# Two stacked graph-attention layers on eight cores: eighteen identity products at the head of TensorE's program in place of ten

## The chip, the cores and the metric

The kernel runs on one Trainium2 chip, with the same program on all 8 cores and eight of the 64 graphs on each. A core has five engines that run side by side: TensorE (in the rows PE, and PEld for its weight loads), VectorE (DVE), ScalarE (ACT), GpSimd (POOL) and SyncE (SP), which here only issues DMA transfers. The metric is the device time of the slowest core in microseconds; less is better. The eight cores share no data.

## The reference, cut to what matters

For each of 64 graphs of 128 nodes with 384 features, a first layer does masked attention with 6 heads, a second one does graph attention with 12 heads, a gate and a skip; each ends in a residual and a layer norm.

```python
q = _heads(seq_inputs @ Wq + bq)
k = _heads(seq_inputs @ Wk + bk)
v = _heads(seq_inputs @ Wv + bv)
scores = jnp.einsum('bhqd,bhkd->bhqk', q, k) / np.sqrt(HEAD_SIZE)
bias = jnp.where(graph_mask, 0.0, NEG)[:, None]
probs = jax.nn.softmax(scores + bias, axis=-1)
ctx = jnp.einsum('bhqk,bhkd->bhqd', probs, v)
...
x = _layernorm(x + _L0_gnn_ref(x, ..., adj), axis=-1)
x = _layernorm(x + _L1_gnn_ref(x, adj, ...), axis=-1)
```

## The kernel before, in words

All work of a core is written out by hand: `ORDERS` holds, for TensorE, ScalarE, VectorE and GpSimd, the list of steps in the order in which that engine runs them, and `run` walks through the list. Semaphores alone tie the engines together. The numbers behind a step of TensorE are the PSUM banks that it writes.

The weights and the transposed activations come in as float32 and are split in two parts: ScalarE writes the high part (`whi` L646 for a weight, `xhi` L659 for a graph's activations) and VectorE or GpSimd the low part (`wlo` L847, `xlo` L376). A projection (`project`, L472) is three products of such parts for each of three 128-row blocks, so nine products in all. A step `qk` is one such group of nine, 256 columns wide: it makes 128 columns of Q or K for two graphs. Steps `qk` 0 to 5 are the first two graphs' Q and K; each waits for its own weight piece (`s_wlo`) and for the two graphs' low parts (`s_xlo[0]`). `qk` 6 is the first of the next two graphs and waits for their low parts (`s_xlo[1]`), the second of which GpSimd makes. ScalarE copies each finished group out of PSUM with its bias (`qkout`, L681). Steps `s` 0 and 1 (L514) are the scores of the first two graphs and wait until all six groups are copied.

The inputs of this head come over SP's queue in a fixed order: weight piece 0 of Q and K, activations of graphs 0 and 1, weight piece 1, the mask, weight piece 2, activations of graphs 2 and 3 (`x_in`), and so on; none of these waits for TensorE. ScalarE's list stands so that `xhi` 2, which needs the second load of `x_in`, comes before `whi` 4 and 5, which are the high parts of the third weight piece.

Ahead of all this TensorE's list has ten steps `warm` (L482). Each is one product of the identity with itself into bank 7, in float32, and nothing reads the result. The trace has two records for each. They wait for the identity alone, which GpSimd makes.

Of the kernel before, what the change touches and what calls it, by code (L numbers as in the profile page):

```python
# [62 lines left out]
ORDERS = {  # L63
    "PE": [
        ("warm", 0, 7), ("warm", 1, 7), ("warm", 2, 7), ("warm", 3, 7), ("warm", 4, 7), ("warm", 5, 7),
        ("warm", 6, 7), ("warm", 7, 7), ("warm", 8, 7), ("warm", 9, 7), ("qk", 0, 0), ("qk", 1, 1), ("qk", 2, 2),
# [1177 lines left out]
```

## Time and profile before

| | |
|---|---|
| median of three runs | 159.99 us |
| the three runs | 159.47, 159.99, 163.6 us |
| the profiled execution: its time, and the span of its slowest core | 159.99 us, 158.5 us |
| spans of the eight cores | 156.4 to 158.5 us |
| TensorE busy in the span | 134.8 us (85%) |
| VectorE, ScalarE, GpSimd busy | 111.2, 95.3, 86.8 us |
| HBM read, written | 7.95 MB, 1.57 MB |

The span runs from the first to the last instruction of a core; what lies around it in the execution's time is 159.99 - 158.5 = 1.49 us. All times in the rows count from the span's start. PEclk is the granted share of TensorE's clock: 1.00 is 2.4 GHz and 0.50 is 1.2 GHz. Each core has records of its own, so a row says which core it is of; without that, it is core 3, the slowest.

### The profile page before, as it was taken

How to read it: one execution, taken by the hardware profiler on the slowest of the kernel's cores; microseconds unless marked ns; L12 is line 12 of the kernel's file. 1: busy time of each engine (PE TensorE's matmuls, PEld its weight loads, DVE VectorE, ACT ScalarE, POOL GpSimd, SP SyncE). 2: the span in 40 equal slices, each digit the busy share in tenths (PEclk: the TensorE clock that was granted, in tenths of full speed). 3: DMA queues.
4: the chain of work that ended last, by engine and by line, in shares of the span. 5: the costliest groups of instructions: out<-in, count | busy, mean ns of one | idle time of the engine just before them, and what ended most of it. 6: DMA issues, size and time to landing. Idle time of an engine off the chain costs nothing.

```text
span 158.5 us, 4087 instructions; the slowest of 8 cores (156.4 to 158.5 us)
## 1 busy us (share of the span) xinstructions
PE 134.8 (85%) x1252; PEld 123.2 (78%) x1252; DVE 111.2 (70%) x271; ACT 95.3 (60%) x284; POOL 86.8 (55%) x122
## 2 busy tenths in 40 slices
PE   5669999999999999999999998998899995966300
PEld 5569999989999799998889896987777874945100
DVE  0073577008775097069998899899999999979581
ACT  3456667866699716974579554866473857531430
POOL 2004103842488986985273499865865969352161
PEclk9999998889999999999999999999999999697855
DMA  4999999400000000000000000010001010100112
GB/s 128 232 315 244 335 309 308 141 0 6 0 0 0 6 0 0 6 0 0 0 4 2 0 6 0 4 50 0 4 4 50 4 52 0 52 4 0 48 50 100
DMA packets 4052, 9.77 MB, mean 62 GB/s; under 512 B 448, under 2 KB 1984, under 8 KB 4032
## 3 DMA queue, kind: packets, MB, share of 16 engines
q1 hardware_dynamic: 4032, 9.52, 19.4%
q8 instruction: 10, 0.16, 0.5%
q14 instruction: 10, 0.08, 0.2%
HBM read 7.95 MB, written 1.57 MB: 60 GB/s over the span
## 4 chain that ended last, share of the span: by engine, by line
PE 49%; DVE 18%; issue 11%; ACT 11%; POOL 4%; DMA 4%; DVEq 1%; POOLq 0%; SPq 0%; ACTq 0%
PE banks L472 33%; DVE weights L975 6%; ACT probs L692 6%; DMA x_in<-xt 4%; PE banks L537 3%; PE banks L524 3%; PE banks L514 3%; PE banks L615 2%; PE banks L620 2%; POOL prod L1142 1%; DVE mix L1019 1%; DVE neg_max L897 1%; DVE sum L1035 1%; DVE sum L918 1%; PE banks L598 1%
## 5 line engine op out<-in xcount | busy, mean ns | idle before, releaser
L975 DVE SCALAR_TENSOR_TENSOR weights<-banks,pqw,clip 128x128 f32<-128x128 f32 x96 | 26.2, 340 | 1.5 <-PE banks L598 1.5
L692 ACT ACTIVATE probs<-masked,neg_max 128x128 f32<-128x128 f32 x48 | 18.7, 393 | 8.3 <-DVE neg_max L897 8.2
L1128 POOL TENSOR_TENSOR probs<-probs,rden 128x768 f32<-128x768 f32 x8 | 11.8, 1470 | 18.6 <-DVE rden L904 18.0
L472 PE MATMUL banks<-xT,w_q 128*128 128x256 f32 x108 | 16.8, 307 | 2.9 <-DVE xT L376 2.9
L472 PEld LDWEIGHTS banks<-xT,w_q 128*128 128x128 f32 x108 | 15.7, 214 | 3.4 <-issue 3.4
L1142 POOL TENSOR_TENSOR prod<-th,const 128x768 f32<-128x768 f32 x8 | 15.0, 1879 | 3.0 <-ACT th L735 2.9
L472 PE MATMUL banks<-xT,w_k 128*128 128x256 f32 x108 | 16.4, 301 | 0.0
L472 PE MATMUL banks<-w_h,x1T 128*128 128x384 f32 x72 | 14.4, 344 | 1.0 <-DVE x1T L840 1.0
L472 PEld LDWEIGHTS banks<-xT,w_k 128*128 128x128 f32 x108 | 15.2, 208 | 0.0
L472 PE MATMUL banks<-w_g,x1T 128*128 128x384 f32 x72 | 15.1, 359 | 0.0
L472 PE MATMUL banks<-w_v,xT 128*128 128x384 f32 x72 | 14.7, 353 | 0.0
L472 PE MATMUL banks<-w_f,cT 128*128 128x384 f32 x72 | 14.3, 342 | 0.5 <-DVE cT L840 0.3
L1164 POOL TENSOR_TENSOR w_rows<-qwT,own_head 96x512 fp32r<-96x512 f32 x8 | 9.0, 1127 | 9.9 <-ACT qwT L796 9.9
L472 PEld LDWEIGHTS banks<-w_g,x1T 128*128 128x128 f32 x72 | 13.9, 205 | 0.0
L376 POOL TENSOR_TENSOR xT<-x_in,xT 128x384 fp32r<-128x384 f32 x6 | 5.5, 916 | 15.3 <-ACT xT L659 15.3
L472 PEld LDWEIGHTS banks<-w_h,x1T 128*128 128x128 f32 x72 | 12.2, 188 | 1.7 <-issue 1.7
L472 PEld LDWEIGHTS banks<-w_v,xT 128*128 128x128 f32 x72 | 12.9, 197 | 0.2
L472 PEld LDWEIGHTS banks<-w_f,cT 128*128 128x128 f32 x72 | 12.3, 188 | 0.9 <-issue 0.9
L840 DVE TENSOR_TENSOR cT<-banks,cT 128x384 fp32r<-128x384 f32 x8 | 4.4, 546 | 11.9 <-ACT cT L711 11.9
L615 PE MATMUL banks<-weights,h 128*32 128x128 f32 x192 | 10.6, 295 | 1.6 <-DVE weights L975 1.6
L1075 POOL TENSOR_TENSOR rstd<-ve,minus_half 128x1 f32<-128x1 f32 x16 | 10.6, 661 | 2.3
L620 PE MATMUL banks<-weights,one_hot 128*32 128x128 f32 x192 | 10.5, 291 | 0.0
(110 smaller groups left out, 316.2 us busy)
## 6 DMA issues: line engine op xcount, KB each, us to landing
x_res<-xn SPq DMA_DIRECT2D x4, 384.0 KB, 9.1
y<-x_res SPq DMA_DIRECT2D x8, 192.0 KB, 1.9
weights<-wqk SPq DMA_DIRECT2D x3, 384.0 KB, 6.6
x_in<-xt SPq DMA_DIRECT2D x3, 384.0 KB, 8.0
w_stage<-wts SPq DMA_DIRECT2D x2, 576.0 KB, 9.7
weights<-wts SPq DMA_DIRECT2D x2, 576.0 KB, 6.2
const<-cst SPq DMA_DIRECT2D x1, 592.0 KB, 9.1
x_in<-xt SPq DMA_DIRECT2D x1, 387.0 KB, 5.6
```

The costliest lines, as they stand in the source:

```text
L376: eng.tensor_tensor(xT[:, t, LO, :, cols], xT_in[:, t, :, cols], xT[:, t, HI, :, cols].bitcast(F32), ALU.subtract).then_inc(s_xlo[k // GRO ...
L472: last = te.matmul(dst, left(a, kt), right(b, kt), start=(kt + n == 0 and not begun), stop=(kt == KT - 1 and n == 2))
L514: last = te.matmul(banks[:, own[b], j * P:(j + 1) * P], head(qT, j, b, k), head(kT, j, b, k), start=True, stop=True)
L524: last = te.transpose(dst[:, j * P:(j + 1) * P], probs0[:, g % 2, b, j * P:(j + 1) * P], ident[:])
L615: te.matmul(dst[t * HD1:(t + 1) * HD1, r * P:(r + 1) * P], h[:, k % H_PLACES, n * HD1:(n + 1) * HD1], weights[:, k % 2, n, :], start=(r == ...
L620: last = te.matmul(dst[t * HD1:(t + 1) * HD1, D:D + P], one_hot[:, r, :], weights[:, k % 2, n, :], start=False, stop=(r == THIRDS - 1))
L692: last = act.activation(probs0[:, k % 2, b, j * P:(j + 1) * P], masked[:, k % 2, n, :], ACT.Exp, bias=neg_max[:, k % 2, n:n + 1], accum_ou ...
L975: last = dve.scalar_tensor_tensor(out=weights[:, g % 2, n, :], in0=src[:, i * P:(i + 1) * P], scalar=pqw[:, g % 2, 0, n:n + 1], in1=clip[: ...
L1075: pool.tensor_tensor(rstd, ve, minus_half[:], ALU.pow).then_inc(made_rstd, 1)
L1128: pool.tensor_tensor(probs, probs, per_head(rden0[:], P), ALU.mult).then_inc(s_norm, 1)
L1142: pool.tensor_tensor(prod[:, :, :, 0:HD1], th[:].rearrange("p (h e) -> p h e", h=H1).unsqueeze(1).broadcast_to([P, 2, H1, HD1]), w_sd.rear ...
L1164: pool.tensor_tensor(w_rows[:, k % 2], over_heads(qwT[:, k % 2, 1, :].bitcast(F32), QUARTER), per_head(own_head[:], P), ALU.mult).then_inc ...
```

## The change

The list of TensorE gets eight further steps `warm`, numbers 10 to 17, right behind the ten that stand there. They too write bank 7, and nothing reads them.

```diff
         ("warm", 0, 7), ("warm", 1, 7), ("warm", 2, 7), ("warm", 3, 7), ("warm", 4, 7), ("warm", 5, 7),
-        ("warm", 6, 7), ("warm", 7, 7), ("warm", 8, 7), ("warm", 9, 7), ("qk", 0, 0), ("qk", 1, 1), ("qk", 2, 2),
+        ("warm", 6, 7), ("warm", 7, 7), ("warm", 8, 7), ("warm", 9, 7), ("warm", 10, 7), ("warm", 11, 7), ("warm", 12, 7), ("warm", 13, 7), ("warm", 14, 7), ("warm", 15, 7), ("warm", 16, 7), ("warm", 17, 7), ("qk", 0, 0), ("qk", 1, 1), ("qk", 2, 2),
         ("qk", 3, 3), ("qk", 4, 4), ("qk", 5, 5), ("qk", 6, 6), ("s", 0, 0, 1), ("s", 1, 2, 3), ("v", 0, 7),
```

On TensorE, at the very start of its program, the identity products (L482) stand ahead of the first groups of Q and K (L472), which are the steps `qk` 0 and 1:

```order
 L439 UNCONDITIONAL_BRANCH
-L482 MATMUL banks<-ident 128x128 x10
+L482 MATMUL banks<-ident 128x128 x18
 L472 MATMUL banks<-xT,w_q 128x256 x9
 L472 MATMUL banks<-xT,w_k 128x256 x9
```

Eight products more stand ahead of the same first group. All 173 rows of TensorE's order are otherwise as they were, and the rows of the other four engines are the same.

On TensorE, what follows in the changed program from the identity products to the first scores (L514) and to V (L472 with w_v):

```order
L482 MATMUL banks<-ident 128x128 x18
L472 MATMUL banks<-xT,w_q 128x256 x9
L472 MATMUL banks<-xT,w_k 128x256 x9
L472 MATMUL banks<-xT,w_q 128x256 x9
L472 MATMUL banks<-xT,w_k 128x256 x9
L472 MATMUL banks<-xT,w_q 128x256 x9
L472 MATMUL banks<-xT,w_k 128x256 x9
L472 MATMUL banks<-xT,w_q 128x256 x9
L514 MATMUL banks<-kT,qT 128x128 x12
L472 MATMUL banks<-w_v,xT 128x384 x18
```

Nothing in this stretch moved but the first row's count.

## Rows read from the trace of the kernel before

**Rows 1.** Spans and granted clock, four of the cores
```profile
core 3: 158.5 us, clock 0.938
core 4: 157.0 us, clock 0.924
core 5: 156.6 us, clock 0.935
core 6: 156.8 us, clock 0.938
```

**Rows 2.** Chain that ended last, by engine, from the page
```profile
PE 49%; DVE 18%; issue 11%; ACT 11%; POOL 4%; DMA 4%; DVEq 1%; POOLq 0%; SPq 0%; ACTq 0%
```

**Rows 3.** Timeline, core 3, TensorE's head: start, length, what, idle before
```profile
1.97 4.61 PE L482 MATMUL banks<-ident 128*128 128x128 f32 x20 [1.97 <-POOL ident L1065]
9.44 2.26 PE L472 MATMUL banks<-xT,w_q 128*128 128x256 f32 x9 [2.86 <-DVE xT L376]
11.50 2.12 PE L472 MATMUL banks<-xT,w_k 128*128 128x256 f32 x9
...
15.10 1.23 PE L472 MATMUL banks<-xT,w_k 128*128 128x256 f32 x9
16.16 1.23 PE L472 MATMUL banks<-xT,w_q 128*128 128x256 f32 x9
...
19.46 1.61 PE L514 MATMUL banks<-kT,qT 64*128 64x128 f32 x24
```

**Rows 4.** Timeline, core 4, TensorE's head
```profile
1.98 4.14 PE L482 MATMUL banks<-ident 128*128 128x128 f32 x20 [1.98 <-POOL ident L1065]
9.36 2.26 PE L472 MATMUL banks<-xT,w_q 128*128 128x256 f32 x9 [3.24 <-DVE xT L376]
...
18.32 1.68 PE L514 MATMUL banks<-kT,qT 64*128 64x128 f32 x24
```

**Rows 5.** Windows, core 4: stretch, TensorE busy, PEclk, DMA share, GB/s
```profile
8.00:10.00 2.00, 0.64 (x3) 0.72 1.01 291
10.00:12.00 2.00, 2.00 (x11) 0.50 0.99 326
```

**Rows 6.** Timeline, core 3, VectorE in the head
```profile
12.35 0.91 DVE L847 SCALAR_TENSOR_TENSOR w_q<-weights,w_q 128x384 fp32r<-128x384 f32 x1 [1.65 <-ACT w_q L646]
```

**Rows 7.** Timeline, core 4, VectorE in the head
```profile
13.21 0.91 DVE L847 SCALAR_TENSOR_TENSOR w_q<-weights,w_q 128x384 fp32r<-128x384 f32 x1 [2.36 <-ACT w_q L646]
```

**Rows 8.** Timeline, core 6, ScalarE, VectorE and TensorE in the head
```profile
13.12 0.53 ACT L659 ACTIVATE xT<-x_in 128x384 fp32r<-128x384 f32 x1 [2.75 <-DMA x_in<-xt]
...
14.17 0.91 DVE L847 SCALAR_TENSOR_TENSOR w_q<-weights,w_q 128x384 fp32r<-128x384 f32 x1 [3.67 <-ACT w_q L646]
...
18.61 1.63 PE L514 MATMUL banks<-kT,qT 64*128 64x128 f32 x20
```

**Rows 9.** Timeline, TensorE near the end, cores 3, 4 and 6 in turn
```profile
131.38 0.63 PE L628 MATMUL banks<-ident,sumsT 128*128 128x128 f32 x4 [0.93 <-ACT sumsT L749]
...
130.19 0.63 PE L628 MATMUL banks<-ident,sumsT 128*128 128x128 f32 x4 [0.92 <-ACT sumsT L749]
...
130.65 0.63 PE L628 MATMUL banks<-ident,sumsT 128*128 128x128 f32 x4 [0.92 <-ACT sumsT L749]
```

**Rows 10.** The same line on core 5
```profile
131.43 0.63 PE L628 MATMUL banks<-ident,sumsT 128*128 128x128 f32 x4 [0.92 <-ACT sumsT L749]
```

**Rows 11.** Windows near the end, core 3, then core 5
```profile
136.00:138.00 2.00, 2.00 (x10) 0.59 0.29 102
...
134.00:136.00 2.00, 1.81 (x12) 1.00 0.00 0
```

**Rows 12.** Windows, core 3: the five engines, PEclk, DMA share, GB/s
```profile
28.00:32.00 4.00, 4.00 (x28) 4.00 (x27) 0.19 (x1) 3.33 (x10) 3.40 (x3) 0.81 0.35 122
...
40.00:60.00 20.00, 19.64 (x161) 18.41 (x160) 12.47 (x21) 13.88 (x44) 16.10 (x24) 1.00 0.00 1
```

## The prediction
> **What bounds the kernel now.** I read the spans of the cores first, then the chain of waits, then TensorE's head on every core, and last the granted clock. The eight cores run the same program, but their spans differ by two microseconds, and the slowest, core 3 at 158.5 us, sets the time [rows 1]. On the chain that ended last TensorE holds 49% [rows 2], and the first long piece of it is the head: Q and K of the first graphs.
>
> That head is run at half speed. On core 3 the identity products take 4.61 us, TensorE then waits 2.86 us for the low part of the activations, and the first group of nine Q products takes 11.50 - 9.44 = 2.06 us to the next start. A later group of the same kind takes 16.16 - 15.10 = 1.06 us [rows 3]. Core 4 shows why: its granted clock is 0.50 from 10 to 12 us, which is 1.2 GHz, though TensorE has no idle there [rows 5]. (Core 3's rows read 1.00 in the same place, but its groups take the long time; its records hold no clock before the first change.)
>
> What TensorE did before is to be seen as well. Core 4's identity products take 4.14 us against 4.61 [rows 3, 4]: there the clock rose before the last of them, and fell again in the idle 3.24 us or just behind it [rows 4, 5]. On core 3 the products ended before any rise. So on either core the products end too early to leave the first groups at the high clock.
>
> **The reach of a head start.** The scores of the first graphs start at 19.46 us on core 3, 18.32 on core 4, 18.61 on core 6 [rows 3, 4, 8]. A line near the end, the transposes of the sums, starts at 131.38, 130.19 and 130.65 on the same cores [rows 9]. The differences are 111.92, 111.87 and 112.04 us. The cores thus are an experiment on the head: what is won up to the scores is still there, to 0.2 us, at 131 us, and no transfer or other engine takes it back. After that line the cores part. The rest of the span is 158.5 - 131.38 = 27.1 us on core 3, 26.8 on core 4, 26.2 on core 6, but 156.6 - 131.43 = 25.2 on core 5 [rows 1, 9, 10]. In that rest the granted clock of core 3 is 0.59 at 136 to 138 us, and core 5's is 1.00 at 134 to 136 [rows 11]. There too the clock falls on some cores, where TensorE has short work between waits, and the change does nothing against that.
>
> **The change, part by part.** It adds eight products, sixteen records, to a place where TensorE waits 2.86 us on core 3. In core 3's row twenty records take 4.61 us, so about 0.22 us each at 1.2 GHz. Thirty-six would end near 1.97 + 36 x 0.22 = 9.9 us if the clock never rose, about 0.5 us after the input's 9.44.
>
> But it should rise. At the high clock I take half of 0.22 us for a record, as a group's time halves. Core 4's twenty records are 4.61 - 4.14 = 0.47 us shorter than core 3's, so about four of them ran at the high clock, and the rise came near 5.5 us, some 3.5 us after the first product [rows 3, 4]. On core 3 the clock has risen by 15.10, after 15.10 - 9.44 = 5.7 us of unbroken work [rows 3]. I put the rise of the changed kernel between these, at 1.97 + 3.5 = 5.5 to 1.97 + 5.7 = 7.7 us. With the rise at 5.5 us, 16 records are done by then and 20 follow in 2.2 us: the end is at 7.7. With the rise at 7.7, 26 are done and 10 follow in 1.1: the end is at 8.8. Both lie ahead of 9.44 (9.36 on core 4), so the products themselves cost nothing; the idle behind them is 0.6 to 1.7 us instead of 2.86 to 3.24. I take it that this is too short for the clock to fall on most cores.
>
> Then the first groups of Q and K run at 1.06 us. On core 3 seven groups from 9.44 are done at 9.44 + 7 x 1.06 = 16.9, and the scores could start at 17.0 us: 2.5 us saved. What is late next is the third weight piece and the second load of activations. `qk` 4 needs VectorE's low part of that piece, which on core 3 ends at 12.35 + 0.91 = 13.3, on core 4 at 13.21 + 0.91 = 14.1, on core 6 at 14.17 + 0.91 = 15.1 [rows 6 to 8]. That step hangs on a DMA: ScalarE waits 2.75 us for `x_in` on core 6 and starts at 13.12 [rows 8], and its list puts this ahead of the weight piece. Four groups at the high clock are done at 13.6. So core 3 goes through, core 4 waits to 14.1, core 6 to 15.1, and three groups follow: scores at 14.1 + 3.2 + 0.1 = 17.4 on core 4, saving 0.9; at 15.1 + 3.3 = 18.4 on core 6, saving 0.2. The third load lands when it lands, and from there on a faster clock has only three groups to shorten.
>
> **The sum.** The time is that of the slowest core. After the change its head is ended by the late load: scores at about 18.2 us, between cores 4 and 6. To the line near the end I add 111.9, and for the rest 27.1, as at least one core of eight should have the long ending, as core 3 has: 18.2 + 111.9 + 27.1 = 157.2 us, 1.3 less than 158.5. The profiled execution took 159.99 us with 1.49 outside the span; the median of the runs is the same 159.99. So 159.99 - 1.3 = 158.7 us, 0.8% less. The bounds of the terms: with a head of 17.4 and an ending of 26.2, 155.5 + 1.49 = 157.0; with no gain in the head, 160.0.
>
> **A rule that speaks against the change.** From 28 to 32 us core 3's granted clock is 0.81 with TensorE busy throughout, and from 40 to 60 us it is 1.00 with TensorE busy 19.64 of 20 us [rows 12]: the drop ended though the work did not. The Trainium skill says (TensorE: Matmul & The Clock Gate, Part 1: The HAM clock gate) that a die goes to 13/16 of the clock when three or more of its cores run dense matmuls, and stays there while that load lasts. The value agrees with the row's 0.81, the lasting does not. By the rule, denser work that begins some 4 us sooner would mean a longer drop; by the row it is the same drop at another place.
>
> **The rivals.**
> - The clock falls after all, in the 0.6 to 1.7 us behind the products or in the wait for the third weight piece, up to 1.5 us on core 6 (13.6 to 15.1). For it: on cores 3 and 5 alike TensorE waits 0.93 us before the line near the end, and the clock then falls on one of the two [rows 9 to 11], so short waits can do it. Against it: the idle at the head is 2.86 us and over where the clock was lost. A core hit so has the head of before, 18.3 to 19.5, and one with the long ending is enough: 19.0 + 111.9 + 27.1 = 158.0, up to 158.5: 159.5 to 160.0 us.
> - The drop to 0.81 comes 4 us sooner and lasts that much longer, as the rule has it. Four microseconds at 0.81 cost 4 x 0.19 = 0.8 us, which takes back most of the 1.3: 159.5 us. For it: TensorE is at the high clock from 9.4. Against it: rows 12.
> - Slower: the products hold TensorE past the arrival of its input. If the clock does not rise within them, they end at 9.9 and the first group starts about 0.5 us late, still at 1.2 GHz: 160.5 us. It decides from the point where the rise comes later than about 9.0 us: by then 32 records are done, and the 4 left at 0.11 us end at 9.44. For it: on core 3 it did not rise within the first 4.61 us. Against it: 9.0 would be 7.0 us of unbroken work, and core 3 needed 5.7 at most.
> - The long ending goes too, since the place where the clock falls near the end shifts with the head: if no core's rest is longer than core 6's 26.2 us, the slowest ends at 18.2 + 111.9 + 26.2 = 156.3, and the time is 157.8 us. For it: core 5's rest is 25.2. Against it: it must hold on all eight cores.
>
> **How the numbers follow.** The forecast, 158.7 us with its own bounds of 158.0 to 159.3, gets 0.56; the falling clock 0.22; the longer drop 0.07; the slower case 0.05; the short ending 0.10. For the range I go down to 157.2, which takes in most of the short-ending case, and up to 160.2, which takes in the two cases of no gain. About 2% is what a measurement of this kernel can tell from no change, so faster means below 156.8 and slower above 163.2. The first needs the early head of 17.4 and no long ending, on all eight cores at once: 0.05. The second has no mechanism here beyond the 0.5 us: 0.02. Within 2%: 0.93.
>
> **What would show it.** The row of the identity products should read x36 and end between 7.7 and 8.8 us, its length well under 36 x 0.22 = 7.9. The idle ahead of the first Q group should be 0.6 to 1.7 us, and the first four groups should start 1.06 us apart. A new idle should stand ahead of the fifth group, ended by VectorE's low part, on cores whose `x_in` landed late. The scores should start between 17.0 and 18.4 us, and the line near the end 111.9 us after them. The forecast is wrong if groups still take 2.06 us, if the distance of 111.9 grows (something behind the scores takes the gain back), or if the first group starts later than 9.7 us.

## The result, and the profile after

The changed kernel takes 158.31 us (median of 20 runs, 157.23 to 159.71) against 160.18 us for the kernel before in the same comparison; the ratio is 0.9887, 95% interval 0.9867 to 0.9908. So it is 1.1% faster: a small gain, but the interval leaves out 1. The prediction was 158.7 us in a range of 157.2 to 160.2. The profiled execution took 158.63 us, its slowest core 157.1.

In the first run without identity products two or more cores ran at a mean clock of 0.80 to 0.82 in every execution, so that run gives no time here, and a second run of the same kernel does.

The head on core 6, the slowest core after, in the timeline of TensorE (start, length, what, idle before); it answers to [rows 3, 4]:

```profile
1.98 6.31 PE L482 MATMUL banks<-ident 128*128 128x128 f32 x36 [1.98 <-POOL ident L1065]
9.11 1.31 PE L472 MATMUL banks<-xT,w_q 128*128 128x256 f32 x9 [0.82 <-DVE xT L376]
10.26 1.23 PE L472 MATMUL banks<-xT,w_k 128*128 128x256 f32 x9
...
14.81 1.30 PE L472 MATMUL banks<-xT,w_q 128*128 128x256 f32 x9 [1.20 <-DVE w_q L847]
...
18.18 1.50 PE L514 MATMUL banks<-kT,qT 64*128 64x128 f32 x22
```

Thirty-six records take 6.31 us, not the 7.9 of the low clock; the idle is 0.82 us, and the first four groups come 1.06 to 1.15 us apart. Then stands the new wait of 1.20 us for VectorE's low part of the third weight piece; six of the eight cores have it, 0.31 to 1.20 us long. On all eight cores the first groups ran at the high clock, and the scores started at 17.4 to 18.3 us; before it was 18.3 to 19.8.

The core whose products ended last is core 3, at 1.97 + 7.19 = 9.16 us:

```profile
1.97 7.19 PE L482 MATMUL banks<-ident 128*128 128x128 f32 x36 [1.97 <-POOL ident L1065]
9.91 1.31 PE L472 MATMUL banks<-xT,w_q 128*128 128x256 f32 x9 [0.75 <-DVE xT L376]
```

The line near the end, which answers to [rows 9, 10], first on core 6, then on core 5:

```profile
129.87 0.63 PE L628 MATMUL banks<-ident,sumsT 128*128 128x128 f32 x4 [0.92 <-ACT sumsT L749]
...
128.94 0.63 PE L628 MATMUL banks<-ident,sumsT 128*128 128x128 f32 x4 [0.92 <-ACT sumsT L749]
```

Core 6 goes from its scores to this line in 129.87 - 18.18 = 111.7 us, where the prediction has 111.9. Its rest is 157.1 - 129.87 = 27.2 us, core 5's 154.1 - 128.94 = 25.2 us. The windows (TensorE, its loads, VectorE, ScalarE, GpSimd, then PEclk) show the same difference between the two cores as [rows 11], and the stretch at 0.81 of [rows 12] is in its place; three windows are core 6's, the last one is core 5's:

```profile
28.00:32.00 4.00, 4.00 (x31) 4.00 (x30) 0.00 (x0) 3.18 (x8) 4.00 (x3) 0.81 0.85 305
40.00:60.00 20.00, 19.84 (x163) 18.62 (x163) 13.08 (x21) 13.70 (x44) 16.82 (x28) 1.00 0.01 2
...
134.00:136.00 2.00, 2.00 (x9) 1.87 (x8) 2.00 (x7) 0.57 (x3) 0.00 (x0) 0.50 0.29 99
...
134.00:136.00 2.00, 1.40 (x9) 1.08 (x7) 2.00 (x6) 1.85 (x5) 1.55 (x2) 1.00 0.29 102
```

So in the profiled pair the scores of the slowest core came 19.46 - 18.18 = 1.28 us sooner, the way to the sums got 0.23 us shorter, the rest 0.1 us longer: 1.4 us, and that is the difference of the spans, 158.5 - 157.1. These are two different cores, 3 before and 6 after. The means over the eight cores say the same without that choice: the scores start at 17.79 us instead of 18.97, the way to the sums is 111.73 instead of 111.97, the rest is 26.3 on both sides, and the span is 155.8 instead of 157.2. Why the way got 0.2 us shorter stays open.

### The profile page after: what moved, and what is told of

It is laid out like the page before. It is cut to its first block, busy times and chain, and to the rows that moved or that the text cites. A ratio compares the mean times of both kernels' runs of the same rounds, so it can differ in the third digit from the quotient of the medians.

```text
span 157.1 us, 4119 instructions; the slowest of 8 cores (154.1 to 157.1 us)
## 1 busy us (share of the span) xinstructions
PE 134.4 (86%) x1268; PEld 122.7 (78%) x1268; DVE 111.2 (71%) x271; ACT 94.8 (60%) x284; POOL 86.7 (55%) x122
## 4 chain that ended last, share of the span: by engine, by line
PE 53%; DVE 16%; issue 10%; ACT 7%; DMA 6%; POOL 4%; SPq 1%; DVEq 1%; POOLq 1%; ACTq 0%
PE banks L472 35%; DVE weights L975 6%; DMA x_in<-xt 6%; PE banks L514 4%; PE banks L537 4%; PE banks L524 3%; ACT probs L692 3%; PE banks L615 2%; PE banks L620 2%; POOL prod L1142 2%; DVE mix L1019 1%; DVE sum L1035 1%; PE banks L598 1%; PE banks L556 1%; POOL w_rows L1164 1%
## 5 line engine op out<-in xcount | busy, mean ns | idle before, releaser
L975 DVE SCALAR_TENSOR_TENSOR weights<-banks,pqw,clip 128x128 f32<-128x128 f32 x96 | 26.2, 342 | 1.6 <-PE banks L598 1.6
L692 ACT ACTIVATE probs<-masked,neg_max 128x128 f32<-128x128 f32 x48 | 18.6, 391 | 8.3 <-DVE neg_max L897 8.2
L1128 POOL TENSOR_TENSOR probs<-probs,rden 128x768 f32<-128x768 f32 x8 | 11.8, 1471 | 16.5 <-DVE rden L904 15.9
L472 PE MATMUL banks<-xT,w_q 128*128 128x256 f32 x108 | 15.5, 290 | 2.0 <-DVE w_q L847 1.2
L472 PEld LDWEIGHTS banks<-xT,w_q 128*128 128x128 f32 x108 | 14.2, 196 | 2.6 <-issue 2.6
L472 PE MATMUL banks<-xT,w_k 128*128 128x256 f32 x108 | 15.5, 290 | 0.0
L472 PE MATMUL banks<-w_h,x1T 128*128 128x384 f32 x72 | 14.4, 344 | 1.0 <-DVE x1T L840 1.0
L472 PE MATMUL banks<-w_g,x1T 128*128 128x384 f32 x72 | 15.1, 358 | 0.0
L472 PE MATMUL banks<-w_f,cT 128*128 128x384 f32 x72 | 14.3, 343 | 0.5 <-DVE cT L840 0.5
L472 PE MATMUL banks<-w_v,xT 128*128 128x384 f32 x72 | 14.5, 349 | 0.0
L472 PEld LDWEIGHTS banks<-xT,w_k 128*128 128x128 f32 x108 | 14.3, 197 | 0.0
L472 PEld LDWEIGHTS banks<-w_g,x1T 128*128 128x128 f32 x72 | 13.9, 205 | 0.0
L472 PEld LDWEIGHTS banks<-w_h,x1T 128*128 128x128 f32 x72 | 12.2, 188 | 1.8 <-issue 1.8
L472 PEld LDWEIGHTS banks<-w_f,cT 128*128 128x128 f32 x72 | 12.3, 188 | 1.0 <-issue 1.0
L472 PEld LDWEIGHTS banks<-w_v,xT 128*128 128x128 f32 x72 | 12.7, 193 | 0.2
```

What stands on the lines that cost most here:

```text
L472: last = te.matmul(dst, left(a, kt), right(b, kt), start=(kt + n == 0 and not begun), stop=(kt == KT - 1 and n == 2))
L692: last = act.activation(probs0[:, k % 2, b, j * P:(j + 1) * P], masked[:, k % 2, n, :], ACT.Exp, bias=neg_max[:, k % 2, n:n + 1], accum_ou ...
L975: last = dve.scalar_tensor_tensor(out=weights[:, g % 2, n, :], in0=src[:, i * P:(i + 1) * P], scalar=pqw[:, g % 2, 0, n:n + 1], in1=clip[: ...
L1128: pool.tensor_tensor(probs, probs, per_head(rden0[:], P), ALU.mult).then_inc(s_norm, 1)
```

## The experiments

Theory A is that of the prediction: the identity products count only if the high clock is still granted when the first group starts, and with it the head is ended by the late load. Theory B gives each product its share, theory C lets TensorE bound the head. D to G are about the end of the program: by D the falling clock makes the long ends, by E the other engines do; by F it depends on where the fall lies against the waits there, so that the change can turn short ends into long ones; by G the head's gain is the whole gain. All kernels compute the whole reference. The experiments ran in three later comparisons. In none of the profiles of the table is there a stretch at 0.81; the way from scores to sums is then 110.2 us, not 111.9, and the kernel before is faster by some 3 us. So each ratio is to the kernel before of its own comparison; of the kernel before there is no profile without that stretch. The table is read from one profile of each kernel: start of the scores, way from there to the transposes of the sums of graph 5 (the line near the end), and rest to the end, in us over the eight cores.

| kernel | scores | to the sums | rest | ratio (95%) |
|---|---|---|---|---|
| e_none2 (0) | 17.9 to 19.6 | 110.2 to 110.3 | 25.1 to 25.2 | 0.9976 (0.9937 to 1.0016) |
| e_14 | 17.2 to 19.3 | 110.2 to 110.4 | 25.1 to 26.2 | 0.9985 (0.9946 to 1.0024) |
| r_after18 | 17.3 to 20.6 | 110.2 to 110.8 | 25.1 to 27.3 | 0.9963 (0.9923 to 1.0003) |
| e_26 | 17.4 to 18.2 | 110.2 to 110.4 | 25.1 to 27.2 | 0.9983 (0.9938 to 1.0028) |
| e_40 | 20.2 to 21.5 | 110.2 to 110.3 | 25.1 to 27.3 | 1.0211 (1.0153 to 1.0269) |
| e_order10 | 17.2 to 19.4 | 110.2 to 110.3 | 25.1 to 25.2 | 0.9987 (0.9938 to 1.0036) |
| e_order18 | 16.8 to 17.3 | 110.3 to 111.5 | 25.1 to 27.2 | 0.9959 (0.9915 to 1.0003) |
| e_fill10 | 18.2 to 21.7 | 110.2 to 110.3 | 25.1 to 25.3 | 0.9964 (0.9931 to 0.9998) |
| e_fill18 | 17.3 to 18.3 | 110.2 to 110.9 | 25.1 to 25.3 | 0.9891 (0.9835 to 0.9946) |
| e_both18 | 16.7 to 17.6 | 110.3 to 111.8 | 25.1 to 25.3 | 0.9894 (0.9841 to 0.9947) |
| e_best | 16.5 to 17.4 | 111.0 to 111.1 | 25.1 to 25.3 | 0.9851 (0.9812 to 0.9890) |

**None, twice.**

```diff
-        ("warm", 0, 7),
...
-        ("warm", 9, 7),
         ("qk", 0, 0),
```

> No identity products at all. Theory A (the products count only if the high clock they bring is still granted when the first Q group starts): the ten of before lose it in the idle behind them, so none is as good as ten. First groups 2.06 us apart, scores at 18.3 to 20 us, time within 0.4 us of before, ratio 0.998 to 1.003. Theory B (each product gains its share, some 1.8 us for eight): ten fewer cost 2.2 us, ratio 1.014.

> No identity products, a second time, for its time. Theory A: ratio 0.998 to 1.006 to ten. Theory B (by share): 1.014.

In the first of them cores 4 to 7 start their scores at 18.6 to 19.6 us; the second gives the time. None is as good as ten (0.9976, a shade under what A expected; the interval holds 1). Theory B's 1.014 is out.

**Fourteen.** The list ends at `("warm", 13, 7)`.

> Fourteen products. Theory A: they end at 6.9 to 7.9 us, so the idle to 9.4 is 1.5 to 2.5 us; some cores lose the clock in it, others keep it, and one that loses it is enough to set the time: 158.8 to 160.0 us, nearer to before than halfway. Theory B (by share): halfway, 159.2 us.

Three cores lost the high clock ahead of or within their first groups, five kept it. The timeline of core 7, which lost it, and the windows of the same core (TensorE busy, PEclk, DMA share, GB/s):

```profile
1.97 5.84 PE L481 MATMUL banks<-ident 128*128 128x128 f32 x28 [1.97 <-POOL ident L1064]
10.18 1.91 PE L471 MATMUL banks<-xT,w_q 128*128 128x256 f32 x9 [2.36 <-DVE xT L375]
11.88 2.12 PE L471 MATMUL banks<-xT,w_k 128*128 128x256 f32 x9
```
```profile
10.00:12.00 2.00, 1.82 (x10) 0.65 0.92 319
12.00:14.00 2.00, 2.00 (x11) 0.50 0.62 140
```

After 2.36 us of idle the second group takes 13.80 - 11.88 = 1.92 us again; its scores start at 19.3 us, while a core that kept the clock starts them at 17.2. That is A's picture. The length of the idle alone does not decide, though: core 0 lost the clock with an idle of 1.84 us, and core 6 kept it with one of 1.94. The time does not tell A from B here.

**Twenty-six.** The list ends at `("warm", 25, 7)`.

> Twenty-six products. They end at 9.5 to 10.6 us, so the first Q group starts up to 1.1 us late, at the high clock. Theory A (the head is then ended by the third weight piece and the late load, and TensorE waits up to 1.2 us for them ahead of the fifth group): the delay falls into that wait, time as with eighteen within 0.4 us, ratio 0.986 to 0.992. Theory C (TensorE bounds the head): the delay shows in full, 0.5 to 1.0 us more than eighteen, ratio 0.993 to 0.996.

The timeline of core 0:

```profile
1.98 8.79 PE L481 MATMUL banks<-ident 128*128 128x128 f32 x52 [1.98 <-POOL ident L1064]
10.53 1.31 PE L471 MATMUL banks<-xT,w_q 128*128 128x256 f32 x9
...
14.88 1.23 PE L471 MATMUL banks<-xT,w_q 128*128 128x256 f32 x9
```

There is no idle ahead of the first group, which starts at 10.53 us, later than any first group of the changed kernel (9.1 to 9.9), and none ahead of the fifth: the delay lies where the wait was. The scores start at 17.4 to 18.2 us, where eighteen had 17.4 to 18.3 in the first comparison. So the head goes as A has it: the 0.5 to 1.0 us of C are not there. But on core 0 the seven groups now follow each other without a wait, 10.53 + 7 x 1.07 = 18.0, so from here on the products themselves would move the scores. The ratio of 0.9983 lies above A's span and C's alike and decides nothing; five of the eight cores have ends of 26.1 us and more, which the experiments below take up.

**Forty.** The list ends at `("warm", 39, 7)`.

> Forty products, to find the point from which they cost. They end at 12.6 to 13.6 us, four groups at 1.06 us end at 16.9 to 17.9, later than the late load needs: scores at 20.2 to 21.2 us, 2.5 to 3 us later than with eighteen, and the same distance to the end: 161 us, ratio 1.003 to 1.010. If instead the distance to the end shrinks, something behind the scores had slack that eighteen do not use: under 160 us.

Scores at 20.2 to 21.5 us, the way to the sums unchanged at 110.2 to 110.3. The ratio, 1.0211, is more than the 1.003 to 1.010 expected: six of the eight cores have long ends besides the late scores. Products that hold TensorE past its input do cost; with eighteen that point was not reached.

**ScalarE's order, with eighteen and with ten.**

```diff
-        ("neg", 0), ("xhi", 2), ("whi", 4),
-        ("qkout", 0), ("whi", 5), ("qkout", 1), ("xhi", 3), ("qkout", 2),
+        ("neg", 0), ("whi", 4), ("whi", 5),
+        ("qkout", 0), ("qkout", 1), ("xhi", 2), ("xhi", 3), ("qkout", 2),
```

> Eighteen products, and ScalarE's list has the high parts of the third weight piece and the first two copies of Q and K ahead of the high part of graph 2, which waits for the late load. Theory A (with the high clock held, the head is ended by that load's place in ScalarE's list): the fifth group no longer waits for it, the seventh starts some 0.8 to 1.3 us earlier, scores at 16.6 to 17.3 us, time 0.7 to 1.2 us under eighteen alone, ratio 0.979 to 0.985. Theory C (TensorE bounds the head at the high clock): no change, ratio 0.987 to 0.991.

> Ten products as before, with the same new order on ScalarE. Theory A: at the low clock TensorE reaches the fifth group at 16 us or later on the slow cores, after the third weight piece, so the order gains nothing: ratio 0.996 to 1.002. If the load bounded the head of before too, it would gain here as much as with eighteen: ratio 0.992 to 0.994.

With eighteen the scores start at 16.8 to 17.3 us, as A expected: the late load's place in ScalarE's list did end the head. The time did not follow: 0.9959 where 0.979 to 0.985 was expected, and r_after18, in another comparison, has 0.9963. Ways of up to 111.5 us and ends of up to 27.2 stand in the table for it. With ten the order gains nothing, as expected.

**Products near the end.** Bank 7 and bank 5 are free at these places.

```diff
-        ("pv1", 5, 6), ("sumsT", 5, 4), ("wb", 6, 7, 0, 5),
+        ("pv1", 5, 6), ("warm", 18, 7), ("warm", 19, 7), ("warm", 20, 7), ("sumsT", 5, 4),
+        ("warm", 21, 7), ("warm", 22, 7), ("warm", 23, 7), ("wb", 6, 7, 0, 5),
...
-        ("pv1", 6, 0), ("sumsT", 6, 3), ("pv1", 7, 6),
+        ("pv1", 6, 0), ("warm", 24, 5), ("warm", 25, 5), ("warm", 26, 5), ("sumsT", 6, 3),
+        ("warm", 27, 5), ("warm", 28, 5), ("warm", 29, 5), ("warm", 30, 5), ("pv1", 7, 6),
```

> Eighteen products at the head, and three, three, three and four identity products in four waits of TensorE near the end (behind the aggregation of graph 5, behind its transposes of the sums, and in the same places of graph 6), into banks that are free there. Theory D (the ends differ by core, 25.2 to 27.2 us behind the transposes of the sums of graph 5, because the clock falls there on some cores): the clock is held at 1.00 from 130 to 147 us on all cores, every end is 25.2 to 25.7 us, time 1.0 to 1.6 us under eighteen alone, ratio 0.977 to 0.983. Theory E (the end hangs on the other engines and the clock there only goes along with it): the same or some 0.3 us slower, ratio 0.988 to 0.991.

> Ten products at the head, and the products near the end. Theory F: without the stretch at 0.81 most ends are short already, so little is left to gain, ratio 0.993 to 1.000, and the rest against eighteen with the same products is the head alone, 0.8 to 1.2 us. With that stretch 0.988 to 0.993. Theory D alone (these products are worth the same under any head): 0.989 here as there.

With eighteen, the timeline of core 6 at the first of these places, and its window there:

```profile
127.33 0.94 PE L482 MATMUL banks<-ident 128*128 128x128 f32 x6
128.32 0.63 PE L628 MATMUL banks<-ident,sumsT 128*128 128x128 f32 x4
128.79 0.83 PE L482 MATMUL banks<-ident 128*128 128x128 f32 x6
130.01 0.50 PE L598 MATMUL banks<-w_rows,qwT 12*128 12x512 f32 x3 [0.39 <-POOL w_rows L1164]
```
```profile
130.00:132.00 2.00, 1.99 (x12) 1.00 0.00 0
```

The transposes of the sums have no idle ahead of them now, the clock stays at 1.00 from 128 to 145 us on all eight cores, and the rest is 25.1 to 25.3 us on all of them. Theory D holds and E falls: the long ends are the clock's. The ratio to the kernel before, 0.9891, is not the 0.977 to 0.983 that D gave, as eighteen alone do not have their 0.9887 in this place; the gain over them is read between comparisons, 0.9891 against 0.9963 (r_after18). With ten products at the head the same addition brings 0.9964 (0.9931 to 0.9998), and all rests are short there too. That is F's span; D's 0.989 under any head is out.

**The changed kernel once more.** Nothing is edited.

> The changed kernel as it is, once more. Theory F (the end goes by where the fall of the clock lies against the waits there, and ten products happen to have short ends where no stretch at 0.81 lies between): without that stretch the scores still start at 17.4 to 18.4 us, but some cores end 26 to 27.2 us behind the sums of graph 5 instead of 25.1, the gain of the head is given back, ratio 0.995 to 1.003. With the stretch, as when it was first measured, 0.986 to 0.991. Theory G (the head's gain is the whole gain anywhere): 0.986 to 0.991 with or without it.

Without the stretch at 0.81 the ratio is 0.9963, interval 0.9923 to 1.0003: F's span, and G's 0.986 to 0.991 is out. So the gain of the first comparison did not come again in full, and the interval just holds no gain at all. Seven of eight cores have the long end, against none in e_none2 and none in e_order10, which has ten products. Core 2 of r_after18, then core 0 of e_none2, in windows at the same place (TensorE busy, PEclk, DMA share, GB/s):

```profile
128.00:130.00 2.00, 0.99 (x7) 1.00 0.00 0
130.00:132.00 2.00, 2.00 (x8) 0.50 0.00 0
```
```profile
130.00:132.00 2.00, 0.98 (x7) 1.00 0.00 0
132.00:134.00 2.00, 1.82 (x11) 1.00 0.00 0
```

The same work, half of it waits, is followed by 0.50 on the one core and by 1.00 on the other. One core shows another of the rivals, core 4, in its timeline (ScalarE's row of the late load first) and its windows:

```profile
13.64 0.52 ACT L659 ACTIVATE xT<-x_in 128x384 fp32r<-128x384 f32 x1 [4.16 <-DMA x_in<-xt]
...
12.02 1.23 PE L472 MATMUL banks<-xT,w_k 128*128 128x256 f32 x9
15.73 1.63 PE L472 MATMUL banks<-xT,w_q 128*128 128x256 f32 x9 [2.49 <-DVE w_q L847]
17.16 2.12 PE L472 MATMUL banks<-xT,w_k 128*128 128x256 f32 x9
...
20.62 1.61 PE L514 MATMUL banks<-kT,qT 64*128 64x128 f32 x24
```
```profile
14.00:16.00 2.00, 0.27 (x2) 1.00 0.78 299
16.00:18.00 2.00, 2.00 (x13) 0.62 0.27 66
18.00:20.00 2.00, 2.00 (x12) 0.52 1.10 270
```

Its load came so late that TensorE waited 2.49 us ahead of the fifth group, and the clock fell after all: scores at 20.62 us, and this core is the slowest, 157.0 us.

**Both, and the gate rows moved.** e_both18 joins ScalarE's order and the products near the end.

> Eighteen products, ScalarE's new order and the products near the end together. If theories A and D hold, the two gains add, as they lie at the two ends of the program: 1.7 to 2.8 us under eighteen alone, 155.5 to 156.6 us, ratio 0.970 to 0.978.

The gains did not add: 0.9894 against 0.9891 of e_fill18. The way from scores to sums grew to 111.8 us, on core 6. VectorE's row there, ahead of the first mask, then the same row on core 0, whose way is 110.3 us:

```profile
19.11 0.36 DVE L859 CAST gate_rows<-exp_less_x 128x384 fp32r<-128x384 f32 x1 [1.50 <-DMA exp_less_x<-hb]
...
17.12 0.35 DVE L859 CAST gate_rows<-exp_less_x 128x384 fp32r<-128x384 f32 x1
```

On core 6 VectorE stood 1.50 us before the bias of the gate, until 19.11 - 17.14 = 1.97 us after the start of the scores, and masks, maxima and exponentials of the first scores stood behind it. On core 0 the row comes 17.12 - 16.68 = 0.44 us after the scores, without a wait. So e_best moves that step:

```diff
-        ("gate_rows", 0), ("mask", 0),
+        ("mask", 0),
...
-        ("rden0", 3), ("sum0", 1),
+        ("rden0", 3), ("gate_rows", 0), ("sum0", 1),
```

> Eighteen products, ScalarE's new order, the products near the end, and VectorE's gate rows, which wait for a bias that lands at 16 to 19 us, moved from ahead of the first mask to behind the low part of graph 3's context. If that wait is what took back the new order's gain (the distance from scores to the sums grew from 110.2 to 111.8 us with it), the distance is 110.2 to 110.5 again, scores at 16.7 to 17.3 us, ratio 0.978 to 0.986, 154 us. If the third load of weights or another wait takes its place, as with the order alone, 0.988 to 0.991.

The ratio is 0.9851 (0.9812 to 0.9890), the lowest of all, though its interval overlaps that of e_fill18, and within the expected span; the way to the sums is not. It is 111.0 to 111.1 us: the spread between cores is gone with the bias, but on core 5 a wait that e_none2 does not have at this group came instead:

```profile
45.14 1.32 PE L472 MATMUL banks<-xT,w_q 128*128 128x256 f32 x9 [0.85 <-DVE sum L918]
```

I had put the step ahead of `sum0` 1, which frees a bank that TensorE wants. A later place was not tried.

## Why the prediction came out, and where it did not

**The products and the clock.** The rise within the products, their end ahead of the input on all eight cores and the kept clock in the idle behind them came as said. One bound was off: the products of cores 3 and 7 end at 9.16 and 9.02 us, past the 8.8 predicted. Core 3's clock rose at 8.1 us, after 6.2 us of products, later than the 5.7 from which I took the bound. It cost nothing, since the first group there started at 9.91 behind an idle of 0.75 us. One of the signs of being wrong did show, a first group later than 9.7 us: 9.91 on core 3, 9.74 on core 7. With the idles of 0.75 and 0.72 us ahead of them it was the input that came late, not the products that ran long, so the sign was a poor one. That the idle of 0.72 to 1.68 us was short enough came out on all eight cores, but with little to spare: e_14 lost the clock on a core after 1.84.

**The supply behind it.** Right, and confirmed from both sides: most of a microsecond more of products disappears in the wait (e_26), and taking the late load out of the way moves the scores to 16.8 to 17.3 us (e_order18). The predicted starts of 17.0 to 18.4 us stand against 17.4 to 18.3.

**The reach.** The gain at the scores was carried to the sums in the changed kernel, 111.7 us against 111.9. It has a limit that the prediction did not have: VectorE's rows of the gate, which wait for a bias, and in the kernel before no core waited for it. No fixed time of the scores marks it, but how far behind them these rows start: 0.44 us behind leaves the way at 110.3 us, 1.97 us behind makes it 111.8 (cores 0 and 6 of e_both18), and core 0 of e_fill18, with scores only at 18.0, has 110.9 with the rows 1.06 us behind.

**The sum.** 18.2 + 111.9 + 27.1 = 157.2 was predicted for the slowest core, and 18.18 + 111.69 + 27.2 = 157.1 measured. That the last term fits so closely is partly luck. The long end was not kept by the cores that had it: core 3's rest went from 27.1 to 26.2 us, core 6's from 26.2 to 27.2, and so core 6 is 157.1 us long after the change where it was 156.8 before, although its scores came 0.43 us sooner.

**The step that failed** is "the change does nothing against that", said of the fall of the clock near the end. For the first comparison it served, since long ends stood on both sides: 27.1 us before, 27.2 after. But the change does something to them. In the clock records of e_none2, whose clock rises among the first groups at 12 to 15 us, the sums of graph 5 come 114.6 to 116.3 us after that rise, and all ends are short. In the kernel before, where the stretch at 0.81 lies between, the same distance is 116.2 and 116.3 on cores 2 and 5, which have the short ends, and 116.6 to 117.9 on the other six, which have the long ones. With eighteen products the rise is at 5 to 8 us, ahead of the input, so it no longer moves with the groups, and the distances spread over 119.5 to 124.6.

Taken over all 76 cores whose profile has neither products near the end nor 0.81 throughout, long ends stand at 116.6 to 117.9, 119.9 to 121.3 and 123.3 to 124.7 us from the last rise at the head, short ones at 114.6 to 116.3, 119.2 to 119.5, 121.4 to 122.9 and 124.8 to 124.9. One core stands against it, core 6 of the first run without products, with 116.3 us and a rest of 27.4. Without the stretch at 0.81 the change thus gives up short ends for long ones, and part of the head's gain goes back (r_after18). That the clock makes the long ends is shown by e_fill18. That the distance from the rise decides which core gets one is read from these cores and was not tested by a run of its own; why it should is open.

**The rivals.** The falling clock is real: none of eight cores in the first profile, one of eight in r_after18, after a wait of 2.49 us, and that one then set the time. The slower case, products that reach past the input by their sheer number, begins between twenty-six and forty. The longer drop did not come. After the change the stretch at 0.81 begins at 19.1 to 22.6 us, before at 18.5 to 21.8, and lasts 13.7 to 15.1 us against 14.3 to 15.2, one profile each; first groups that run at the high clock some four microseconds sooner did not move it. The Trainium skill (TensorE: Matmul & The Clock Gate, Part 1: The HAM clock gate) has the die stay at 13/16 while the dense load lasts. In this pair the measurement decides: it ended at 33 to 38 us with TensorE busy on, and the 0.8 us of that rival were not lost. But the trace of the first run without products does agree with the page: there cores 0 to 3 stayed at 0.81 from 20 or 21 us up to 156 to 159 us, while cores 4 to 7 never fell to it.

## What to carry to other kernels

Work that only keeps TensorE's clock up is worth something when it reaches up to the first real work, and nothing when it ends too early: ten products were worth as much as none. Look then for what supplies the next groups, as that ends the gain, and for the place where the clock falls next, as it can take the gain back. In the later comparisons eighteen products at the head (r_after18, 0.9963) and a small filler near the end (e_fill10, 0.9964) can hardly be told from no products at all (e_none2, 0.9976); together they were worth 1.1% (e_fill18).

## What the runs showed of the hardware that was not expected

The stretch at 0.81 stood in every core of the first two profiles for some 14 to 15 us, and in none of the table's; the kernel before took 160.18 us in the one, 156.76 and 157.82 us in two of the others. It came by pairs of cores: after the change it lasted 13.7 us on cores 0 and 1, 13.9 on 2 and 3, 15.1 on 4 to 7. Short waits can cost the high clock too: near the end two idles of 0.9 and 1.0 us, with a few products between them, stand ahead of a fall on some cores, and the same two leave the clock at 1.00 on others.
